# Expert rows added to per-token sums by accumulating indirect writes, and first loads in order of need

## What was changed

Experts: each scattered row carries four more numbers (its token's row, its second weight, the difference of the two weights, and its first expert). VectorE works out a block's targets and weights from them, scales the result, and GpSimd adds it to the sums of its tokens with two indirect writes of 128 rows, one after the other landed. The sums are cleared during attention; at the end they are loaded plainly. The low part of W3 moves from GpSimd to VectorE.

Start: c and the first part of `wmod` are loaded first, the shift and scale of the first sequence are computed on all partitions at once, the small tables are issued by GpSimd, and the modulation rows are finished behind the first norm.

```diff
-            def block_split(k, s):
-                out_weights_lo(k + 1, 1 - s)
-                weights_lo(k + 2, s, 0)
-                weights_lo(k + 2, s, 1)
+            def add_rows(k, s, t):
+                if t == 0:
+                    pool.wait_ge(s_yo, k + 1)
+                    tick(2)
+                    nc.gpsimd.drain()
+                nc.gpsimd.indirect_dma_start(sums_dram[:, :], bass.IndirectOffsetOnAxis(to_row[:, s, t:t + 1], 0),
+                                             yrow[s][:, t, :], None, compute_op=ALU.add).then_inc(s_added, 16)
+            def rows_added(k, t):
+                pool.wait_ge(s_added, 32 * k + 16 * t)
+                tick(4)
+                nc.gpsimd.drain()
+            def block_split(k, s, add, after):
+                for t in range(2):
+                    if add:
+                        if after or t == 1:
+                            rows_added(k - 1, t)
+                        add_rows(k - 1, 1 - s, t)
+                    weights_lo(k + 2, s, t)
+                    nc.gpsimd.drain()
...
-            for n in range(B * T):
-                if n >= RING:
-                    pool.wait_ge(s_fin, n - RING + 1)
-                for k in range(TOP):
-                    at_k = (n // T * TOP + k) * T + n % T
-                    nc.gpsimd.indirect_dma_start(Yg[:, TOP * (n % RING) + k, :], None, expert_dram[:, :],
-                                                 bass.IndirectOffsetOnAxis(
-                                                     place_u[:, at_k:at_k + 1], 0)
-                                                 ).then_inc(s_yg[n % RING], 16)
+            for k in range(NBK - 3, NBK):
+                for t in range(2):
+                    rows_added(k, t)
+                    add_rows(k, k % 2, t)
...
+            def row_targets(k, s, added):
+                if added:
+                    dve.wait_ge(s_added, 32 * k - 32)
+                row = [xrow[s][:, :, E + i:E + i + 1].rearrange("p t i -> p (t i)") for i in range(4)]
+                V_.tensor_copy(to_row[:, s, :], row[0])
+                V_.tensor_scalar(is_first[:, :], row[3], table_f[:, 0, bass.ds(k, 1)], None, ALU.is_equal)
+                V_.drain()
+                V_.tensor_tensor(is_first[:, :], is_first[:, :], row[2], ALU.mult)
+                V_.drain()
+                V_.tensor_tensor(to_weight[:, s, :], is_first[:, :], row[1], ALU.add).then_inc(s_meta, 1)
+                V_.drain()
+            def out_weights_lo(k, s):
+                dve.wait_ge(s_w3_hi, k + 1)
+                V_.tensor_tensor(W3_lo[s], W3s[s], W3_hi[s].bitcast(F32), ALU.subtract).then_inc(s_w3_lo, 1)
-            def keep_rows(k, s, stored):
+            def keep_rows(k, s, reused):
                 dve.wait_ge(s_o, HC * k + HC)
-                if stored is not None:
-                    dve.wait_ge(s_ys[s], stored)
-                V_.tensor_copy(yrow[s].rearrange("p t e -> p (t e)"), bank[2 + s][:, :]).then_inc(s_yo, 1)
+                if reused:
+                    dve.wait_ge(s_added, 32 * k - 32)
+                for t in range(2):
+                    last = V_.tensor_scalar(yrow[s][:, t, :], bank[2 + s][:, t * E:(t + 1) * E],
+                                            to_weight[:, s, t:t + 1], None, ALU.mult)
+                last.then_inc(s_yo, 1)
-            def expert_block(k, s, half_k, old, ahead):
+            def expert_block(k, s, old, ahead):
                 hidden(k, 2, (lambda: rows_lo(k + 1, 1 - s)) if ahead else None)
                 if old > 0:
-                    keep_rows(k - 1, 1 - s, None if old < 3 else half_k * 16 + 16 * (s - 1))
+                    keep_rows(k - 1, 1 - s, old >= 3)
                 hidden(k, 3)
                 if ahead:
+                    out_weights_lo(k + 1, 1 - s)
                     for i in range(2):
                         hidden(k + 1, i)
+                    row_targets(k + 1, 1 - s, old > 0)
...
+            sp.wait_ge(s_added, 32 * NBK)
+            for b in range(B):
+                sp.dma_start(YB[b], sums_dram[b * S:(b + 1) * S, :].rearrange("(t p) e -> p t e", p=P)
+                             ).then_inc(s_sums_in[b], 16)
...
+            def combine(b, g):
+                half = slice(g * TG, (g + 1) * TG)
+                y = YB[b][:, half, :]
+                V_.tensor_tensor(y, y, gb_rows[:, b:b + 1, :].to_broadcast([P, TG, E]), ALU.mult)
+                V_.drain()
+                V_.tensor_tensor(XF[b][:, half, :], XF[b][:, half, :], y, ALU.add).then_inc(s_fin, 1)
...
+            pe.wait_ge(s_silu_wide, 1)
+            pe.wait_ge(s_load_first, 16)
+            for c in range(C):
+                last = mm(wide[0], silu_wide[:, c, :], stage_mod[0][:, c, 0:2 * E], start=(c == 0), stop=(c == C - 1))
+            last.then_inc(s_first_ps, 1)
...
+            pe.wait_ge(s_load_qkv, 48)
+            transpose_weights(range(3))
+            pe.wait_ge(s_loadm, 32)
...
             pe.wait_ge(s_load, 16 * NLOAD)
...
+            transpose_weights(range(3, len(wt_banks)))
+            pe.wait_ge(s_wt_sb, len(wt_banks))
```

More of the change, by code:

```diff
@@ L79, in adaln_two_layer_kernel @@
     BLANKS = ROWS // P
-    assert ROWS % P == 0 and BLANKS <= B * H0 * S // P
+    RW = E + 4
+    SUMS = B * S + P
+    CLEARED = SUMS // P
+    assert ROWS % P == 0 and BLANKS + CLEARED <= B * H0 * S // P
     mod_rows_dram = nc.dram_tensor("mod_rows_scratch", (2, B, NMOD), F32, kind="Internal").ap()
-    routed_dram = nc.dram_tensor("routed_rows_scratch", (ROWS, E), F32, kind="Internal").ap()
-    expert_dram = nc.dram_tensor("expert_rows_scratch", (NBK * BLK, E), F32, kind="Internal").ap()
+    routed_dram = nc.dram_tensor("routed_rows_scratch", (ROWS, RW), F32, kind="Internal").ap()
+    sums_dram = nc.dram_tensor("expert_sums_scratch", (SUMS, E), F32, kind="Internal").ap()
     heads_dram = nc.dram_tensor("heads_scratch", (B, S, E), F32, kind="Internal").ap()
@@ L156, in adaln_two_layer_kernel @@
         place_all = sb("place_all", [P, B, TOP * T])
-        weight_all = sb("weight_all", [P, B, TOP * T])
+        weights = sb("weights", [P, TOP * T])
+        blank = sb("blank", [P, RW])
+        own_row = sb("own_row", [P, T])
+        to_row = sb("to_row", [P, 2, 2], U32)
+        to_weight = sb("to_weight", [P, 2, 2])
+        is_first = sb("is_first", [P, 2])
         region = sb("region", [P, NX])
@@ L183, in adaln_two_layer_kernel @@
             "p (b m) e -> p b m e", m=2)
-        h0 = at(8, T, E)
+        h0 = X
+        mod_rows = at(8, 2, NMOD)[0:B]
+        mod_tmp = at(32, 2, 2, E)[0:B]
+        mod_tmp2 = at(36, 2, 2, E)[0:B]
         levels = spike_levels(STEPS, BETA, THRESHOLD)
[L188 to L191, removed]
+        stage_sq = [at(2 * i, C, E, space=arena) for i in range(9)]
+        stage_fc = at(18, FC, E, space=arena)
+        stage_proj = at(26, C, F, space=arena)
+        stage_mod = [at(34 + 12 * l, C, NMOD, space=arena) for l in range(2)]
+        c_rows = at(58, 2, E, space=arena)[0:B]
+        silu_rows = at(60, 2, E, space=arena)[0:B]
+        silu_wide = KV[1]
         QT = at(0, C, S)
@@ L219, in adaln_two_layer_kernel @@
         O1 = at(48, TG, E)
-        XB = [at(k, TG, E, space=arena) for k in (56, 60, 0, 4)]
+        XB = [at(k, TG, E, space=arena) for k in (56.25, 60.25, 0, 4)]
         EM = at(8, C, 4, P, space=arena)
         NB = at(12, TG, E, space=arena)
[L224 to L227, removed]
+        routed = [at(16 + TG * RW / KB * i, TG, RW, space=arena) for i in range(4)]
+        H3 = [r[:, :, 0:E] for r in routed]
+        hT3 = at(32.25, C, GT, space=arena)
+        MODV = [MOD[:, :, :, :], at(36.25, 2 * 6, E, space=arena).rearrange("p (l m) e -> p l m e", l=2)]
+        AL = [at(48.25 + 4 * i, TG, E, space=arena) for i in range(2)]
         hTa = Hn[:, 0:TG, :].rearrange("p (c a) e -> p c (a e)", c=C)
@@ L254, in adaln_two_layer_kernel @@
         G_lo = [at(60 + i, BLK, space=split) for i in range(HC)]
[L256 to L260, removed]
+        blocks_of = at(33, NX, NX)
+        nblk = at(33.5, NX)
+        upto = at(33.75, NX)
+        past = at(34, NBK, NX)
+        past_rows = at(36, NBK, NX)
         table_f = at(38, 2, NBK)
         table = at(38.5, 2, NBK).bitcast(I32)
-        place_u = at(39, B * TOP * T).bitcast(U32)
         past1 = at(40, NBK)
         first1 = at(40.25, NBK)
[L266 to L271, removed]
+        YB = [at(8 * b, T, E) for b in range(B)]
         XF = [Hn[:, :, :], hT[:, :, :].rearrange("p c (a e) -> p (c a) e", e=E), at(44, T, E), X[:, :, :]]
@@ L291, in adaln_two_layer_kernel @@
         s_loadm = sem("s_loadm")
+        s_loadc = sem("s_loadc")
+        s_load_first = sem("s_load_first")
+        s_load_qkv = sem("s_load_qkv")
+        s_silu_wide = sem("s_silu_wide")
+        s_first_ps = sem("s_first_ps")
+        s_first_shift = sem("s_first_shift")
         s_wt_ps = sem("s_wt_ps")
@@ L395, in adaln_two_layer_kernel @@
         s_yo = sem("s_yo")
```

(158 more changed lines are left out.)

121 lines of the change are left out of this document (37 added, 84 removed).

## The program it belongs to

```python
mod = (_silu(c) @ wmod).reshape(4, 6, 1, -1)          # sa, ca, ga, sb, cb, gb
h = _layernorm(x) * (1 + ca) + sa
x = x + ga * attention(h)
h = _layernorm(x) * (1 + cb) + sb
x = x + gb * ffn(h)
# the ffn of layer 1
logits = xf @ Wg
top_w, top_i = jax.lax.top_k(logits, 2)
top_w = jax.nn.softmax(top_w, axis=-1)
combine = jnp.einsum('nk,nke->ne', top_w, jax.nn.one_hot(top_i, 8))
h = jnp.einsum('nc,ech->enh', xf, W1)
g = jnp.einsum('nc,ech->enh', xf, W2)
y = jnp.einsum('enh,ehc->enc', jax.nn.silu(h) * g, W3)
out = jnp.einsum('enc,ne->nc', y, combine)
```

## Baseline

| | |
|---|---|
| median of 3 runs | 3258.11 us (3255.54 to 3265.51) |
| profiled execution | 3252.35 us, span 3250.6 us |
| TensorE busy | 2836.3 us, 87% |
| VectorE busy | 2272.7 us, 70% |
| ScalarE busy | 1990.6 us, 61% |
| GpSimd busy | 1983.7 us, 61% |

### Its profile

How to read it: one execution, slowest core, us unless ns; L and a number is a source line. 1 busy time by engine, 2 the same in 40 slices (tenths; PEclk the granted TensorE clock), 3 DMA queues, 4 the chain that set the end, 5 groups by cost and what they waited for, 6 DMA issues and landing times.

```text
span 3250.6 us, 59913 instructions
## 1 busy us (share of the span) xinstructions
PE 2836.3 (87%) x20532; PEld 2202.9 (68%) x20532; DVE 2272.7 (70%) x4087; ACT 1990.6 (61%) x2643; POOL 1983.7 (61%) x1340
## 2 busy tenths in 40 slices
PE   2999998999998999998999996888898985599980
PEld 1777776777775777776777774555565654599980
DVE  2688787787887787887887884576776675355544
ACT  2788785787875887875887873344333333366651
POOL 0699893799891998991998980111121203677766
PEclk8999999999999999999999998999999997799995
DMA  4699999799997998985998995001010001777754
GB/s 137 127 196 197 185 195 181 143 198 185 193 200 149 175 176 148 158 157 106 160 157 150 157 156 143 7 20 39 20 42 24 33 7 39 246 232 231 231 161 147
DMA packets 1219682, 455.87 MB, mean 140 GB/s; under 512 B 1081520, under 2 KB 1192888, under 8 KB 1219392
## 3 DMA queue, kind: packets, MB, share of 16 engines
q1 hardware_dynamic: 1206448, 431.12, 64.2%
q0 software_dynamic: 6752, 19.94, 1.8%
q10 hardware_dynamic: 6192, 1.11, 0.2%
HBM read 114.63 MB, written 68.99 MB: 56 GB/s over the span
## 4 chain that ended last, share of the span: by engine, by line
POOLq 34%; PE 26%; issue 15%; POOL 14%; DVE 4%; ACT 3%; DMA 1%; DVEq 1%; SPq 1%; ACTq 0%
POOLq L627 18%; POOLq L622 11%; POOL split L633 5%; POOL work L621 5%; POOLq L640 3%; PE pv_bank L904 3%; PE score_c L916 3%; PE pv_bank L961 2%; PE score_c L978 2%; POOL work L726 1%; PE pv_bank L1057 1%; PE score_b L1057 1%; PE score_b L1058 1%; PE pv_bank L1059 1%; PE score_b L1059 1%
## 5 line engine op out<-in xcount | busy, mean ns | idle before, releaser
L808 PE MATMUL score_a<-split 128*128 128x512 f32 x2064 | 527.8, 406 | 36.8 <-issue 13.8
L808 PE MATMUL score_b<-split 128*128 128x512 f32 x2064 | 514.5, 398 | 20.0 <-POOL split L633 12.7
L621 POOL TENSOR_SCALAR work<-work,filt_h 128x1024 f32<-128x1024 f32 x180 | 512.4, 2847 | 10.2 <-issue 10.2
L808 PE MATMUL score_c<-split 128*128 128x512 f32 x2016 | 503.0, 399 | 17.4 <-POOL split L633 13.4
L808 PEld LDWEIGHTS score_a<-split 128*128 128x128 f32 x2064 | 383.2, 192 | 117.2 <-issue 37.4
L675 POOL TENSOR_TENSOR work<-work,bqkvu_row 128x1024 f32<-128x1024 f32 x32 | 77.5, 2420 | 594.1 <-ACT work L1154 594.1
L808 PEld LDWEIGHTS score_b<-split 128*128 128x128 f32 x2064 | 375.2, 188 | 94.9 <-issue 14.7
L808 PEld LDWEIGHTS score_c<-split 128*128 128x128 f32 x2016 | 366.3, 188 | 89.8 <-issue 15.4
L823 PEld LDWEIGHTS pv_bank<-V_head,arena 128*128 128x128 f16 x4096 | 227.1, 96 | 135.5 <-issue 130.3
L623 POOL TENSOR_TENSOR hT<-hT,work 128x1024 f32<-128x1024 f32 x128 | 306.2, 2392 | 14.1
L823 PE MATMUL pv_bank<-V_head,arena 128*128 128x49 bf16 x4096 | 281.5, 186 | 2.9 <-DMA arena<-work 2.8
(11 more groups left out here) (299 smaller groups left out, 6613.0 us busy)
## 6 DMA issues: line engine op xcount, KB each, us to landing
work<-in_L_ffn_W_dram SPq DMA_DIRECT2D x117, 512.0 KB, 4.6
routed_rows_scratch<-KV SPq DMA_DIRECT2D x288, 128.0 KB, 2.7
work<-routed_rows_scratch SPq DMA_DIRECT2D x39, 256.0 KB, 4.1
expert_rows_scratch<-work SPq DMA_DIRECT2D x39, 256.0 KB, 4.1
arena<-work SPq DMA_TRANSPOSE x512, 4.4
X<-in_L_attn_query_dram SPq DMA_DIRECT2D x10, 512.0 KB, 6.7
heads_scratch<-work SPq DMA_DIRECT2D x4, 1024.0 KB, 5.5
arena<-heads_scratch SPq DMA_DIRECT2D x8, 512.0 KB, 4.1
```

The lines of the kernel that those rows point to most:

```text
L621: nc.gpsimd.tensor_scalar(tap, K_raw[:, c, t:t + S], filt_h[i][:, c, t:t + 1], None, ALU.mult)
L808: last = mm(scores[lt % 3][:, ks], w[:, c, q], k[i][:, c, ks], start=(c == 0 and w is Q_hi and k is Kt_hi), stop=(c == C - 1 and w is Q_lo))
```

## Timing with the edit

The kernel now needs 4.1% more time.

The changed kernel takes 3391.34 us (median of 4 runs, 3386.77 to 3395.93) against 3256.86 us for the kernel before in the same comparison: a ratio of 1.041, 95% interval 1.0396 to 1.0423. The profiled execution took 3386.77 us, its span 3385.0 us, which is 134.4 us more than the span before.

The account below looks back on a forecast made before the run. TensorE bounds the expert blocks at 9.07 us before the change, a ring over the additions at 11.5 us after it. 3258 - 26 - 52 + 87 gave about 3267 us, put at 3270, 8 in 10 between 3200 and 3320.

Parts of the forecast that it names:

- The start: Kernel start: first transposes at about 53 us instead of 78.8, as shift and scale are computed on the spot; saving 26 us.
- The end: Last matmul to the end: 42 us instead of 95, as summed rows are loaded in place of 64 gathers; saving 52 us.
- The moved split of W3: Expert blocks: the weight split moved to VectorE fits in its wait and is no part of the 87 us lost.
- The ring: Expert blocks: VectorE's targets wait for both earlier additions; 11.5 us a block, 2.4 more in 36 blocks, about 87 us lost.
- rows scaled to second addition issued: Expert block: gated product, copy and SiLU 1.2, ScalarE's split 1.05, GpSimd's half 2.4, tick and drain 0.4 us.
- second addition, issue to VectorE's next operation: Expert block: second addition 2.4 us if it lands like the scatter, estimated 3.2 us with its read.
- landing to next product (targets): Expert block: VectorE's work on the next block's targets after the additions land, 0.7 us.
- product to rows scaled: Expert block: VectorE's small operations up to the kept rows, 2.5 us.
- The strongest other side: Expert blocks: additions land early enough that TensorE stays full; about 3182 us. Chance given for faster by over 0.3%: 0.34.

## Review

### Why the prediction was right in its mechanism and wrong in its size

**The start, forecast 26 us less: right.** The first transposes came 32.9 us earlier, and the rows for the experts had landed 28.5 us earlier.

**The end, forecast 52 us less: right.** From TensorE's last matmul to the end it took 45.1 us, in place of 92.2 (which the prediction had put at 95): 47.1 us less.

**The moved split of W3 costs nothing: right.** With the additions and the targets left out, but the split of 1.22 us and the scaling still on VectorE, a block took 9.07 us, as before the change.

**The ring, forecast 87 us more: right in kind, far too small.** The prediction said that VectorE prepares the targets of block k+1 only when both additions of block k-1 have landed, that the work behind it frees TensorE and starts the next additions, and that this closes a ring of 11.5 us a block. The ring is there: VectorE waited 170.6 us for landings in 36 blocks, and TensorE 128.4 us for VectorE. But a block took 14.5 us, and the stretch grew by 210 us. The length of this ring is the term that failed. In one block of the trace, 14.88 us long, the terms were:

| part of the ring | forecast | measured |
|---|---|---|
| rows scaled to second addition issued (gated product and SiLU, ScalarE's split, GpSimd's split, tick and drain) | 1.2 + 1.05 + 2.4 + 0.4 = 5.05 us | 3000.60 to 3008.14 = 7.54 us |
| second addition, issue to VectorE's next operation | 3.2 us | 3008.14 to 3011.86 = 3.72 us |
| landing to next product (targets) | 0.7 us | 3011.86 to 3013.30 = 1.44 us |
| product to rows scaled | 2.5 us | 3013.30 to 3015.47 = 2.17 us |

The largest miss is the first line. The sum went by the chain over ScalarE and GpSimd's split and had no term for the first addition. But GpSimd cannot issue the second before the first has landed, which took 5.4 us from its issue, 1.4 us past the end of the split that ran beside it; and ahead of both additions the program has a tick (an operation on one column) and a drain, 0.93 us together, which had been put at 0.4 us once. Two things make the first landing cost what it does. The weight loads beside it hold it back: with the weight loads shrunk to 64 and 128 KB it landed after 3.8 us in the median in place of 5.3. And GpSimd is held twice, by the wait for the landing and by the drain behind its split, which did not end before the addition had landed. When the second half was added to sums of its own, without that wait, the drain alone kept the order, and the kernel took 3374.31 us, only 17 us less.

**What the loss is made of.** The main cause of the slower kernel is the additions in each block, with their waits: with them left out it took 3218.78 us in place of 3391.34, 173 us less. The stretch that grew by 210 us, from the last scattered row to TensorE's last matmul, comes apart as follows, in the order in which things were taken out:

- 72.8 us are the ring through VectorE's targets: with four buffers for targets and weights in place of two, all additions kept, the stretch took 511.8 in place of 584.6 us and the kernel 3318.04 us.
- 87.8 us are what the additions cost beyond that (424.0 us with them left out). By the trace it is GpSimd's own sequence of drain, issue, split and landing, which with four buffers took 12.8 us a block, longer than TensorE's 9.07; no run takes a part of it out by itself.
- 46.5 us are the work on the targets (377.5 us with it left out too).
- 2.9 us are left over the 374.6 us of the kernel before.

The prediction saw the first and had no term for the second and for the hold of the conversion in the third, so the ring was not the only limit: taking it away would not have made the kernel faster than before.

Storing the rows in place of adding them gave 45 us back, and shrinking the weight loads beside them 35 us; both lie inside the first two parts and are not to be added to them.

**A cost that nobody had in the sum.** With the additions left out a block still took 10.3 us, and with the targets left out too 9.07; the kernel went from 3218.78 to 3167.06 us. In the first of these the conversion of 128x2 targets to integers took 2.20 us and ended with GpSimd's split to within 0.03 us; with four buffers it took 0.16 us in the blocks where no split ran beside it. The Trainium skill, "SBUF — State Buffer", section "SBUF: two separate sides", says that VectorE in its two-port modes and GpSimd share a port pair by exclusive lock, and that the later one waits for the whole instruction; the trace agrees, with 2.20 us for the conversion, though it shows only that the two end together, and neither the lock nor the mode that the conversion ran in. In the changed kernel the ring hides this: GpSimd's split is in its last tenths of a microsecond when the conversion comes, and it takes 0.21 us.

**The strongest other side, 3182 us with a ring that costs nothing** (26 and 52 off 3258 are 3180), is close to what the kernel does without additions and targets, 3167.06 us, whose end is 15 us shorter because no last additions are waited for. So the two ends were well priced, and it was the middle that decided.

### What to carry to other kernels

Where an engine off the critical path takes on a wait for a landing, write down the whole loop that this closes, every landing, drain and issue in it, and hold it against the time of one block; here a loop with two landings one after the other in it made 9.07 us into 14.5. A drain counts as a wait for the engine's own writes: here it held GpSimd until they had landed, also where the program no longer waited for them. Price the parts that seem hidden as well as the chain that seems longest, and then ask what one engine's own sequence takes when the loop is opened: more buffers open a loop (73 us), but not an engine that is full. An accumulating write is not priced like a plain one.

The Trainium skill, "DMA: Bandwidth & Descriptors", section "Rules for kernel authors", says that an accumulating write must wait for an earlier one on the same bytes to land, or its sum is lost. No run here lets two such writes meet on one token's sums, so nothing here shows it; it is why the kernel lets each addition land before it issues the next.

### What the runs showed of the hardware

- An indirect write of 128 rows of 1 KB that adds kept GpSimd for 1.56 us and landed after 3.6 to 3.9 us with small loads beside it, and after up to 6.7 us beside the full ones. A plain one kept GpSimd for 0.98 us; the second of a block landed after 2.4 us.
- A drain of GpSimd with such a write in flight did not end before the write had landed, adding or plain: wherever it went on for more than 0.3 us past the split beside it, it ended 0.08 us after the landing (103 times in four kernels). In one block of the kernel with a second tensor of sums it ended 2.05 us after its split.
- GpSimd's split right behind an adding write took 2.9 us, in place of 2.4 us right behind a plain one.
- VectorE's conversion of 128x2 numbers took 3.50 us in a block of the kernel with four buffers (2968.31 to 2971.81), while GpSimd's split ran to 2971.78, and 0.16 us in blocks where no split ran beside it.
- TensorE's granted clock, 0.99 from 2815 to 3100 us before the change, was 0.85 from 2796 to 3290 us after it, a mean over both of its levels (1.2 and 2.4 GHz), with waits of up to 5.8 us in each block. It was back at 1.00 in the kernel without additions and targets, where TensorE did not pause, and also in the kernel without the additions, where it paused for up to 1.7 us in each block (2830 to 3100 us). No run changes the clock alone, so its share in the loss is not shown. These rows of the changed kernel and of the kernel before (stretch, us, busy us of each engine with instructions, clock, DMA share, GB/s) show it:

```profile
2796.00:3290.00 494.00, 368.47 (x2567) 361.94 (x2566) 213.89 (x532) 208.59 (x404) 285.96 (x236) 0.85 0.53 143
```

```profile
2815.00:3100.00 285.00, 284.53 (x2367) 284.16 (x2368) 144.90 (x314) 192.46 (x380) 224.99 (x95) 0.99 0.72 234
```
